# Attention stage of a graph network: edge one-hots from ScalarE's Abs and Relu instead of VectorE's comparisons

### What does this kernel compute?

```python
i, j = (edge_index[0], edge_index[1])
xh = (x @ lin_w.T).reshape(n, h, d)
a_dst = jnp.einsum('nhd,hd->nh', xh, attn_dst)
a_src = jnp.einsum('nhd,hd->nh', xh, attn_src)
alpha = a_dst[i] + a_src[j]
alpha = jnp.where(alpha >= 0, alpha, 0.2 * alpha)
ealpha = jnp.exp(alpha)
denom = jax.ops.segment_sum(ealpha, i, num_segments=n)
attn = ealpha / (denom[i] + 1e-09)
out = jax.ops.segment_sum(attn[:, :, None] * xh[j], i, num_segments=n)
```

### Which lines change?

ScalarE makes `OH`: for each of the eight tiles it writes |key - iotaF| as bf16 into a new buffer `AWAY`, and then for the whole batch relu(1 - AWAY) as float32 into `OH`. It does so for the next batch right after the exponential of the present one, and waits for its own last Abs, and for the matmuls that still read the slot. VectorE's comparisons go, and its last two `take_sums` of a batch follow the others directly.

```diff
@@ -1288,12 +1288,13 @@
             OHT = ph.sb("OHT", [P, 2, B, P], BF16)
             AL = ph.sb("AL", [P, 2, B, H])
             MSG = ph.sb("MSG", [P, 2, B, HA])
+            AWAY = ph.sb("AWAY", [P, B, P], BF16)
             keys_in = [ph.sem(f"keys_in{s}") for s in range(2)]
             rows_in = tile_rows_in[ph.name]
             idx_ready, oh_ready, oht_ready = ph.sem("idx_ready"), ph.sem("oh_ready"), ph.sem("oht_ready")
             dst_done, al_ready, exp_ready = ph.sem("dst_done"), ph.sem("al_ready"), ph.sem("exp_ready")
             msg_ready, agg_done, added, seq = ph.sem("msg_ready"), ph.sem("agg_done"), ph.sem("added"), ph.sem("seq")
-            part_ready = ph.sem("part_ready")
+            part_ready, away = ph.sem("part_ready"), ph.sem("away")
             sums_bank = [2 + u % 6 for u in range(B)]
             with nc.Block() as block:
                 @block.sync
@@ -1313,12 +1314,26 @@
 
                 @block.scalar
                 def _(act):
+                    def one_hot(b, s):
+                        if not (isinstance(b, int) and b == 0):
+                            act.wait_ge(oh_ready, b)
+                        for u in range(B):
+                            ins = nc.scalar.activation(AWAY[:, u, :], iotaF[:, :], ACT.Abs,
+                                                       bias=by_src_key[:, bass.ds(b * B + u, 1)], scale=-1.0)
+                        ins.then_inc(away, 1)
+                        act.wait_ge(away, b + 1)
+                        if not (isinstance(b, int) and b < 2):
+                            act.wait_ge(agg_done, (b - 1) * B)
+                        nc.scalar.activation(OH[:, s], AWAY[:, :, :], ACT.Relu, bias=1.0, scale=-1.0).then_inc(oh_ready, 1)
+                    one_hot(0, 0)
+
                     def turn(t):
                         for s in range(2):
                             b = t * 2 + s
                             act.wait_ge(al_ready, b + 1)
                             nc.scalar.activation(MSG[:, s, :, H * D:HA], AL[:, s, :, :],
                                                  ACT.Exp).then_inc(exp_ready, 1)
+                            one_hot(b + 1, 1 - s)
                     over_turns(act, turn)
 
                 @block.vector
@@ -1334,13 +1349,6 @@
                             dve.wait_ge(added, b * B + u)
                         to = sums1[:, bass.ds(places[u] * HA, HA)]
                         nc.vector.tensor_tensor(to, to, bank(sums_bank[u])[:, 0:HA], ALU.add).then_inc(added, 1)
-
-                    def one_hot_half(b, s, half):
-                        us = slice(half * B // 2, (half + 1) * B // 2)
-                        return nc.vector.tensor_tensor(
-                            OH[:, s, us], iotaF[:, :].unsqueeze(1).to_broadcast([P, B // 2, P]),
-                            by_src_key[:, bass.ds(b * B + half * (B // 2), B // 2)].unsqueeze(2)
-                            .to_broadcast([P, B // 2, P]), ALU.is_equal)
 
                     def weigh(s, q):
 
@@ -1356,7 +1364,6 @@
 
                     dve.wait_ge(keys_in[0], 16)
                     one_hot_nodes(0)
-                    one_hot_edges(OH, 0, 0, by_src_key).then_inc(oh_ready, 1)
 
                     def turn(t):
                         for s in range(2):
@@ -1382,13 +1389,8 @@
                                     take_sums(b - 1, q + 2, places)
 
                             if not first:
-                                dve.wait_ge(agg_done, b * B)
-                            one_hot_half(b + 1, 1 - s, 0)
-                            if not first:
-                                take_sums(b - 1, 6, places)
-                            one_hot_half(b + 1, 1 - s, 1).then_inc(oh_ready, 1)
-                            if not first:
-                                take_sums(b - 1, 7, places)
+                                for u in (6, 7):
+                                    take_sums(b - 1, u, places)
                             places = load_places(dve, by_src_w, b, WINDOWS - 1)
                             for u in range(2):
                                 take_sums(b, u, places)
```

### What does the profiler show before the change?

The page is one execution under the profiler, slowest core; times in us unless marked ns, Lnnn a source line. Parts: engine busy times, 40 slices in busy tenths (PEclk is TensorE's granted clock), DMA queues, the critical chain, the costliest instruction groups (busy, mean ns, idle before and its releaser), DMA issues. The chain is left out here.

```text
span 11021.4 us, 193955 instructions
## 1 busy us (share of the span) xinstructions
PE 6592.9 (60%) x56418; PEld 5683.4 (52%) x56419; DVE 5622.1 (51%) x10761; ACT 1286.3 (12%) x2098; POOL 6872.2 (62%) x6528
## 2 busy tenths in 40 slices
PE   4334444432488888888566666666556666666565
PEld 3333333332355555566455555555446666666455
DVE  4665656513576766765311111117745555555587
ACT  0220000010000000000100000006510000000053
POOL 1777888875377777775277777770027777777500
PEclk5555555555677777777555555555558888888755
DMA  1111111121122222221133332327634444444375
GB/s 30 47 46 41 41 41 41 40 52 37 40 50 49 50 50 49 50 49 34 35 78 77 78 78 76 78 76 219 183 96 119 122 121 116 121 120 120 104 240 156
DMA packets 596240, 895.88 MB, mean 81 GB/s; under 512 B 169326, under 2 KB 231824, under 8 KB 596192
## 3 DMA queue, kind: packets, MB, share of 16 engines
q1 hardware_dynamic: 361264, 567.97, 16.5%
q0 software_dynamic: 234928, 327.28, 14.4%
HBM read 705.28 MB, written 189.42 MB: 81 GB/s over the span
## 5 line engine op out<-in xcount | busy, mean ns | idle before, releaser
L291 POOL DMA_INDIRECT gate_a_G<-gate_table,idx_now x1616 | 1694.4, 1049 | 1249.6 <-DVE idx_now L312 727.5
L291 POOL DMA_INDIRECT mean_G<-x_pad,idx_now x1616 | 1902.7, 1177 | 672.7 <-issue 481.6
L291 POOL DMA_INDIRECT attention_G<-att_table,idx_now x1616 | 1673.2, 1035 | 592.6 <-issue 502.6
L291 POOL DMA_INDIRECT edge_a_G<-edge_table,idx_now x1616 | 1538.0, 952 | 769.3 <-issue 473.2
L2025 PE MATMUL PS<-parts,gate_a_OHT 128*128 x19392 | 1442.4, 250 | 782.1 <-DVE gate_a_OHT L1979 782.1
L2025 PEld LDWEIGHTS PS<-parts,gate_a_OHT 128*128 128x128 bf16 x19392 | 1408.5, 115 | 816.8 <-issue 816.8
L344 PE MATMUL PS<-mean_G,mean_OH 128*128 128x65 f32 x3232 | 741.6, 421 | 1242.2 <-DMA mean_G<-x_pad,idx_now 1240.4
L1425 PE MATMUL PS<-attention_MSG,attention_OH 128*128 128x260 f32 x3232 | 1219.9, 554 | 363.8 <-DVE parts L1336 363.0
L344 PEld LDWEIGHTS PS<-mean_G,mean_OH 128*128 128x128 f32 x3232 | 704.5, 330 | 1292.8 <-issue 1292.8
L312 DVE COPY idx_now<-src_idx 128x8 uint32 (+1 forms) x408 | 73.5, 181 | 2403.0 <-DMA edge_a_G<-edge_table,idx_now 1287.6
L1425 PEld LDWEIGHTS PS<-attention_MSG,attention_OH 128*128 128x128 f32 x3232 | 871.6, 284 | 646.7 <-DVE parts L1336 469.0
(11 more groups left out here) (438 smaller groups left out, 8515.4 us busy)
## 6 DMA issues: line engine op xcount, KB each, us to landing
held<-gate_a_HS SPq DMA_DIRECT2D x202, 260.0 KB, 2.2
gate_b_HS<-held SPq DMA_DIRECT2D x202, 260.0 KB, 3.3
gate_a_CODES<-code_flat SPq DMA_DIRECT2D x204, 256.0 KB
attention_KEYS<-key_flat SPq DMA_DIRECT2D x203, 256.0 KB
one_hots<-mean_OHB SPq DMA_DIRECT2D x202, 256.0 KB, 2.1
edge_a_KEYS<-key_flat SPq DMA_DIRECT2D x202, 256.0 KB, 3.8
held<-edge_a_HS SPq DMA_DIRECT2D x202, 256.0 KB, 2.1
edge_b_HS<-held SPq DMA_DIRECT2D x202, 256.0 KB, 3.4
```

Of the source, the lines that this page charges most:

```text
L291: pool.indirect_dma_start(out=ring(s, u), out_offset=None, in_=table, in_offset=bass.IndirectOffsetOnAxis(ap=idx_now[:, s, u:u + 1], axis= ...
```

### How long did it take before?

| what | value |
|---|---|
| time, median of 3 runs | 10996.78 us (10989.12 to 11003.18) |
| profiled execution: time, span | 11023.35 us, 11021.4 us |
| busy over the span: PE, DVE, ACT, POOL | 60%, 51%, 12%, 62% |
| attention stage, 2960 to 5172 us: PE busy | 1793.64 us |
| the same: DVE busy | 1529.99 us |
| the same: ACT busy | 47.59 us |
| the same: POOL busy | 1673.23 us |
| the same: TensorE clock, share of full | 0.74 |

### Faster or slower?

Run time stayed within half a per cent, down by 0.29%.

The changed kernel takes 10973.30 us in the median (10950.14 to 10990.22, 20 runs); the kernel before, timed beside it, 11001.39 us (10986.98 to 11032.39, 20 runs). The ratio is 0.9971, with a 95% interval of 0.9965 to 0.9978: faster by 0.29%, some 28 to 32 us (by the medians and by the ratio), where 0.47% was forecast. The two executions that were profiled lie further apart, 57.8 us (spans of 11021.4 and 10963.6 us): the one before took 22 us more than the median of its kernel, the one after 8 us less.

What follows compares the result with a forecast made beforehand. The prediction took GpSimd's gathers to bound the attention stage; 0.31 us less stretching in three quarters to all of 202 batches, 47 to 63 us, led to a forecast of 10945 us, range 10890 to 10992.

Steps and rivals of the forecast that it cites:

- What set the pace: Attention stage: GpSimd's eight gathers take 10.0 us of a batch's roughly 10.8; VectorE's spared 1.36 us only lengthens its wait.
- The main cause: Attention stage: a gather starting inside a two-input SBUF operation of VectorE ends late, 0.31 us over the median in a one-hot half.
- The size in the stage: Attention stage: without the one-hot halves, 0.31 us saved in three quarters to all of 202 batches, 47 to 63 us.
- The weightings: Attention stage: their hits on gathers stay; one gather just behind a weighting's start took 1.37 us.
- it has room: ScalarE, attention stage: eight Abs of about 0.31 us, Relu about 1.04 and waits make about 4 us of over 10.
- The fear of function tables swapped twice per batch: ScalarE, attention stage: late chain makes each batch 0.3 us longer, 60 us in all, near 11057 us; chance of slower 0.08.
- The estimate that the one-hots would be ready only when they were before: Attention stage: ScalarE's one-hots ready about when VectorE's second half was before, about 4 us of work after the exponential.
- the step from the stage to the whole: Whole kernel: the attention stage's gain of 47 to 63 us was carried into a forecast of 10945 us.
- a rival in which hits that move undo the gain: Attention stage: phases shift, another weighting is hit instead, and the time stays as it is; chance within 0.2% 0.20.

### Why was the prediction right in kind and too large for the whole?

**What set the pace: right.** It said that GpSimd's gathers bound the attention stage, 1.25 us each with their gap, and that sparing VectorE 1.36 us per batch would only lengthen VectorE's wait for gathered rows. The stage's 62.9 us between the two traces are all in the gathers' own time (1673.2 to 1610.3 us), and GpSimd's idle time did not move (592.6 and 592.1). The wait for rows grew by little (395.7 to 420.2 us); VectorE's idle time ahead of its additions grew more (205.4 to 325.6). And a run that gave VectorE two operations per batch of 0.61 us back, with one input in PSUM, kept the whole gain of the stage (2129.2 us from first to last gather, against 2125.4 after and 2188.3 before).

**The main cause: right, and shown.** The kernel is faster because a gather that starts while VectorE works on two inputs from SBUF ends late, and the change takes away two such operations per batch. Before, 155 gathers started inside one of the two comparisons that made the one-hots and took 1.254 us in the mean instead of 0.947, 47.6 us in all. With the comparisons done again into an unused buffer, 165 gathers were stretched to 1.255 us and the stage was back at 2182.0 us; with the first input of a comparison seven eighths as wide in PSUM, 197 gathers that started inside it took 0.941 us. The Trainium skill, SBUF — State Buffer, section "Who interferes with whom", says that a VectorE instruction with two inputs in SBUF contends with a GpSimd instruction that reads SBUF, and one with at most one such input (outside its faster two-port modes) does not; these two runs agree, 1.255 us against 0.941.

**The size in the stage: right.** Forecast were 47 to 63 us, 0.31 for each of 151 to 202 gathers. Both kernels ended right behind the attention stage differ by 54.1 us (5176.60 to 5122.46). The comparisons' 47.6 us in the trace are at the low end of the forecast. The weightings still hit as many gathers (267 before, 269 after), as said, but cost less (91.3 to 79.7 us in all), which the prediction had not counted on.

**ScalarE: right that it has room.** Eight Abs take 2.44 us, the Relu 1.06, and a run that has all this beside VectorE's comparisons spends no longer in the stage than the kernel before (2182.0 against 2188.3 us). The fear of function tables swapped twice per batch didn't come true: the first Abs starts 0.14 us behind the start of the exponential. The estimate that the one-hots would be ready only when they were before was too careful: they are ready 3.75 us behind the start of the exponential, where VectorE's second comparison had ended about 6.1 behind it.

**What failed: the step from the stage to the whole.** The sum took every other stage as fixed. The whole gained about 30 us (28.1 by the medians) of the stage's 54, and the rest was lost in gate_a, a loop of gathers in the fourth layer that the change does not touch: 2241.4 us from first to last gather against 2215.6 in the two traces. There too VectorE stretches gathers, and the batches come about 10.4 or 11.1 us apart: in six traces every slow step holds exactly three stretched gathers, and nearly all others outside GpSimd's pauses two or fewer. With 14 VectorE instructions fewer ahead of the loop, one of gate_a's operations starts 0.08 us behind its indices instead of 0.15, and 158 steps are slow instead of 104. Fourteen tiny fills put ahead of gate_a in the changed kernel bring back the 0.15, with 60 slow steps and 2182.5 us, and the whole to 0.9948 (0.9935 to 0.9962) of the kernel before: the full gain, 0.9953 having been forecast. Two such fills in the kernel before make it slower, 1.0017 (1.0006 to 1.0028). So with the same offset in gate_a in both kernels the change is worth about half a per cent: 0.9948 against 1 with the 0.15, and 0.9971 against 1.0017 with the 0.08. The prediction had a rival in which hits that move undo the gain, but looked for them in the attention stage, and they moved in another. That the time still fell into the range is owed to the range's width, not to a term for gate_a.

**What stays open.** That the place in VectorE's program decides the offset is shown by six kernels, two of them made for it; why it does is not. Nor is it shown how 0.07 us makes more slow batches: with the 0.15, single traces have anything from 44 to 104 slow steps, and only the ratios of many runs carry the difference. Nor do single traces settle how much of a kernel's spread from run to run is the share of slow batches.

### What carries over to other kernels?

Where GpSimd's gathers set the pace, look which of VectorE's operations take two inputs from SBUF, and count the gathers that start inside one: that count times the stretch is an estimate of the gain of moving the operation to ScalarE, or only one of its inputs to PSUM. Sort the gathers by every operation that they start in, since gate_a's one-input comparison stretched them too. Before a difference of some tenths of a per cent is put down to a change, compare the stages that it does not touch, since a loop whose gathers and vector operations lock into a rhythm can give back, or add, as much as the change itself. A pair of kernels ended behind the changed stage tells the two apart cheaply.

### What did the runs show of the hardware that was not expected?

- The loop of gate_a runs at about 10.4 or 11.1 us a batch with the same instructions, and a shift of 2 or 14 instructions ahead of it on VectorE changes the start of one operation by 0.07 us and the whole kernel by 0.17% (slower, 2 fills in the kernel before) or about 0.23% (faster, 0.9948 against 0.9971 after).
- GpSimd pauses behind every 112 gathers, in all four gather stages of the six kernels that run to the end: for 1.9 to 2.4 us in the first three and 2.2 to 3.1 in gate_a, where the slow rhythm sets in behind 79 of 84 pauses.
- ScalarE's operations don't stretch gathers: in the kernel after, 323 that started inside an Abs or the Relu, and inside no VectorE operation other than an addition, took 0.944 us in the mean and 0.954 at most.
- Two inputs in SBUF are not the only case: in gate_a of the kernel after, 203 of the 209 gathers that started inside the comparison of one 16-bit tensor with a key per partition took over 1.05 us (mean 1.181 over the 209). None of 186 inside the addition with one input in PSUM did, nor any of 40 inside the reduction (mean 0.945 each).
